# Newton steps between the low parts on GpSimd, and the scaling ahead of VectorE's first chunk, in a fused attention and MLP layer

### What is the reference?

```python
# x: (16, 512, 128), f32; 8 query heads of 128, 2 key/value heads with latents of 32; hidden width 512
x = layernorm(x + attention(x))             # causal attention, not touched by the change
h = silu((x @ w1.T) * w1_s) * ((x @ w2.T) * w2_s)
h = gelu((h @ h1.T) * h1_s)                 # erf form
h = gelu((h @ h2.T) * h2_s)
x = layernorm(x + (h @ w3.T) * w3_s)        # eps 1e-5, over the 128 features
```

### Which lines change?

On GpSimd the Newton rounds of tile t-1, which stood behind the four low parts of tile t+1, now stand between them: low part 0, round 0, low part 1, round 1, low part 2, round 2, low part 3. On VectorE `scale(t - 2)` stands ahead of `b_chunk(t, 0)`, not behind it. No operation is added, dropped or altered.

```diff
@@ GpSimd @@
             def tile(t, par, before, left):
-                if left:
-                    for c in range(FC):
+                for c in range(FC):
+                    if left:
                         a_rest(t + 1, c)
-                if before:
-                    for n in range(NEWTON):
-                        newton(t - 1, n)
+                    if before and c < NEWTON:
+                        newton(t - 1, c)
@@ VectorE @@
             def tile(t, par, before, left):
-                b_chunk(t, 0)
                 if two_before(t):
                     scale(t - 2)
+                b_chunk(t, 0)
                 b_chunk(t, 1)
```

### Where does the old version spend its time?

One profiled execution on the slowest core, in us unless ns is written; L12 is line 12 of the kernel. 1 busy time (PEld: TensorE's weight loads), 2 busy tenths in 40 slices (PEclk: granted clock), 3 DMA queues, 4 the chain that ended last, 5 costly groups with the idle time before them and its releaser, 6 DMA issues.

```text
span 915.9 us, 17799 instructions
## 1 busy us (share of the span) xinstructions
PE 850.8 (93%) x5058; PEld 570.2 (62%) x5058; DVE 632.1 (69%) x1864; ACT 557.4 (61%) x989; POOL 294.2 (32%) x572
## 2 busy tenths in 40 slices
PE   5888899999999999999999779999999999999994
PEld 4454455656656565655654357777777777777772
DVE  3769977778777787787876235666666666666653
ACT  2134656666666766667666466666666666666662
POOL 1022322333323333333233122333333333333332
PEclk9569989999999999999999888999999999999997
DMA  5322422322323223232230000000000000000000
GB/s 157 79 83 61 108 59 73 89 62 67 89 68 87 63 68 87 68 86 64 67 72 21 3 0 1 13 13 12 11 11 11 11 11 11 11 11 11 12 12 23
DMA packets 30162, 42.81 MB, mean 47 GB/s; under 512 B 9776, under 2 KB 10800, under 8 KB 29872
## 3 DMA queue, kind: packets, MB, share of 16 engines
q1 hardware_dynamic: 28928, 41.98, 17.6%
q10 hardware_dynamic: 1200, 0.41, 0.2%
HBM read 12.48 MB, written 4.19 MB: 18 GB/s over the span
## 4 chain that ended last, share of the span: by engine, by line
PE 53%; issue 24%; POOL 12%; DVE 7%; ACT 2%; DMA 1%; POOLq 1%; SPq 1%; DVEq 0%; ACTq 0%
PE bank_max L570 10%; PE bank_s L602 8%; PE bank_pv L623 8%; PE bank_pv L612 8%; POOL qs L478 6%; POOL newton_t L474 4%; PE bank_b L671 3%; PE bank_pv L692 2%; PE bank_pv L693 2%; POOL newton_y L474 2%; PE bank_max L574 2%; PE bank_a L503 1%; PE bank_a L529 1%; PE bank_a L505 1%; PE bank_a L504 1%
## 5 line engine op out<-in xcount | busy, mean ns | idle before, releaser
L836 ACT ACTIVATE probs<-bank_s 128x512 f32<-128x512 f32 (+1 forms) x352 | 183.5, 557 | 152.9 <-PE bank_s L602 150.8
L692 PE MATMUL bank_pv<-qs,h_hi 128*128 128x512 f32 x512 | 206.9, 404 | 2.2 <-POOL qs L478 1.4
L693 PE MATMUL bank_pv<-qs,h_hi 128*128 128x512 f32 x512 | 204.8, 400 | 0.0
L1041 DVE CUSTOM_DVE_ANT_0 bank_max<-bank_max,max_mask 128x384 f32<-128x384 f32 (+1 forms) x256 | 157.7, 637 | 51.5 <-issue 48.0
L570 PE MATMUL bank_max<-ks,qs 96*128 96x256 f32 (+2 forms) x512 | 159.0, 370 | 15.4 <-DVE mx L1037 6.7
L478 POOL TENSOR_TENSOR qs<-probs,qs 128x512 fp32r<-128x512 f32 x64 | 82.6, 1292 | 216.6 <-ACT qs L904 216.5
L909 ACT ACTIVATE tmp<-bank_pv,sh 128x512 f32<-128x512 f32 x128 | 88.0, 688 | 101.3 <-PE bank_pv L693 100.1
L570 PEld LDWEIGHTS bank_max<-ks,qs 96*128 96x128 f32 x512 | 96.8, 201 | 74.4 <-DVE mx L1041 38.6
L602 PE MATMUL bank_s<-qs,ks 98*128 98x512 f32 (+1 forms) x352 | 140.8, 431 | 2.3 <-ACT probs L836 2.2
L441 POOL TENSOR_TENSOR gate<-mean_of 128x1 f32<-128x1 f32 x128 | 25.7, 201 | 341.5 <-ACT probs L836 341.5
L692 PEld LDWEIGHTS bank_pv<-qs,h_hi 128*128 128x128 f32 x512 | 97.6, 191 | 33.5 <-POOL qs L478 9.9
(11 more groups left out here) (176 smaller groups left out, 1352.8 us busy)
## 6 DMA issues: line engine op xcount, KB each, us to landing
qs<-q_hi SPq DMA_DIRECT2D x252, 64.0 KB, 2.0
x_f<-xT_dram SPq DMA_DIRECT2D x32, 256.0 KB, 2.8
qs<-q_lo SPq DMA_DIRECT2D x128, 64.0 KB, 2.0
out_dram<-tmp SPq DMA_DIRECT2D x16, 256.0 KB, 2.0
qs<-nmT SPq DMA_DIRECT2D x64, 8.0 KB, 1.9
tmp<-h1T_dram SPq DMA_DIRECT2D x1, 1024.0 KB, 5.1
tmp<-h2T_dram SPq DMA_DIRECT2D x1, 1024.0 KB, 4.9
tmp<-wqT_dram SPq DMA_DIRECT2D x1, 512.0 KB, 3.4
```

Of the source, the lines that this page charges most:

```text
L692: mm(dst, w_hi, m_hi, start=start, stop=False)
L693: return mm(dst, w_hi, m_lo, start=False, stop=stop)
L836: A(probs_of(j)[:, h:h + n, :], bank_s[k % 2][:, 0:n * width_of[j]].rearrange("p (h t) -> p h t", h=n), ACT.Exp).then_inc(s_exp, 1)
L1041: V.tensor_tensor_reduce(scores, scores, max_mask[:, T - width:T], 1.0, LOWEST, ALU.add, ALU.max, mx[:, at:at + 1]).then_inc(s_mx, 1)
```

### How long did it take before?

| what | before |
|---|---|
| time, median of 3 (lowest to highest) | 916.06 us (915.11 to 916.85) |
| the profiled execution: its time, its span | 917.65 us, 915.9 us |
| busy: TensorE, VectorE, ScalarE, GpSimd | 850.8, 632.1, 557.4, 294.2 us |
| MLP tile, from one `turn_back` to the next (702.14 to 725.09 us) | 22.95 us |
| `turn_back` on TensorE, idle behind `sq` of VectorE, all 16 | 23.5 us |
| first chunk of `b` on TensorE's weight loads, idle behind `qs` of GpSimd at 719.54 us | 0.42 us |
| VectorE idle ahead of `b` 0's low part at 721.68 us | 1.50 us |
| GpSimd's Newton step, undisturbed | 0.20 us, one every 0.28 us |

### Did it help?

Run time stayed within half a per cent, down by 0.32%.

| what | before | after |
|---|---|---|
| time, median of 8 (lowest to highest) | 915.54 us (914.02 to 916.85) | 912.17 us (909.43 to 912.76) |
| ratio, 95% interval | | 0.9968 (0.9955 to 0.9981) |
| span of the profiled execution | 915.9 us | 910.3 us |
| mean MLP tile, from the first to the fourteenth `turn_back` (13 tiles) | 22.86 us (587.83 to 884.97) | 22.48 us (585.66 to 877.93) |

The change makes the kernel 0.32% faster, about 3.4 us, where 9 us were forecast.

The account below looks back on a forecast made before the run. TensorE was taken to set the pace, busy 22.1 of 23.0 us per tile. Hole minus price, 14 x (1.25 - 0.6) = 9 us saved, gave 907 us, range 897 to 919.

Parts of the forecast that it names:

- The hole ahead of turn_back: TensorE's idle time before turn_back's transposes, behind VectorE's scaling of `sq`: would vanish, about 1.25 us per tile, 14 tiles.
- The price: GpSimd's fourth low part comes later, so the next tile's first chunk waits on TensorE: 0.6 us per tile.
- the delay could reach 1.1 us: Fourth low part on GpSimd: each round meets a `ks` subtraction, one step lasting 0.53 us; delays may reach 1.1 us.
- the 0.25 us of delay: Fourth low part on GpSimd: nominally 0.25 us later, from rounds of 1.1 us in gaps of 0.94, 1.42, 0.93.
- The strongest objection: `ks` subtractions stretch GpSimd's long low parts, fourth 2 us late; TensorE loses net 0.75 us per tile, 926 us; slower: 0.18.
- The scaling's place: VectorE scales in its idle 1.50 us ahead of the first chunk, ending two microseconds before TensorE needs it.

### Why was the prediction right in its direction and wrong in its size?

**The hole ahead of turn_back: right.** The prediction said that TensorE's hole ahead of the transposes that turn the norm back (`turn_back`) would vanish, worth 1.25 us per tile. Before, the last product and the first product behind the transposes started 1.89 us apart (723.61 to 725.50), after it 0.59 us (720.25 to 720.84): 1.30 us in this tile, 1.14 us in the neighbouring one, since two kinds of tile alternate; the mean of the two is 1.22 us. In these tiles TensorE no longer waits there at all.

**The price: right in kind, too small. This is the step that failed.** The first chunk of `b` on TensorE waits for the last of four low parts that GpSimd makes, and the Newton rounds now stand ahead of it. The prediction put 0.6 us per tile on this later fourth low part. It came 0.99 us later in one kind of tile (8.17 us behind the first instead of 7.18) and 0.70 in the other. What TensorE lost by it are 0.95 us in one tile (1.33 us between two products that stood 0.38 us apart) and 0.68 us in the next (716.19 - 715.13 - 0.38), 0.81 us in the mean of the two. The net is 1.22 - 0.81 = 0.41 us, and the mean tile shortened by 0.38 us (22.86 to 22.48), where 0.65 us had been forecast. Over the 13 tiles that is 4.9 us. Of the 9.1 us forecast (14 x 0.65) the larger price took 14 x 0.21 = 2.9 us and the slightly smaller hole 0.4; the rest is taken up below.

**Main cause, as the runs show it.** The change traded one wait of TensorE for another nearly as long: for each microsecond that it no longer waits for the scaling, it waits two thirds of one more for the fourth low part, which GpSimd makes behind three Newton rounds. With only the third round moved back behind the fourth low part the kernel took 898.04 us, ratio 0.9808 (0.9779 to 0.9836), and a tile 21.65 us: the whole price gone, the whole gain kept. The 0.83 us between 22.48 and 21.65 is the price, 0.81 as added up above.

**Why the rounds were too long.** The prediction said that steps which meet a subtraction of VectorE last longer, and that the delay could reach 1.1 us; it then took about the middle of what it had worked out. It reckoned with 0.53 us for such a step. Three steps of a tile, one in each round, went from 0.20 us to between 0.52 and 0.72; in the tiles of the larger price all three last 0.64 us or more. In one run VectorE's subtraction for the third layer's low parts (`ks`), which the Newton steps meet, was replaced by an instruction of the same 0.69 us with one input from SBUF, not two; the kernel then computes something else, and TensorE waits once for the four low parts of that layer. There all Newton steps lasted 0.20 us (at most 0.22), the fourth low part came as early as before the change (7.19 us behind the first), and the kernel took 898.61 us, ratio 0.9818 (0.9792 to 0.9844). The rounds themselves fit the idle stretches: the 0.25 us of delay that the prediction took for rounds that meet nothing measured 0.01. The edit changed the form of the instruction together with its inputs, and no run separates these two. The Trainium skill states in "SBUF — State Buffer", section "Who interferes with whom", that a VectorE instruction with two SBUF inputs contends with a GpSimd instruction that reads SBUF, and which of them blocks depends on the order of issue. By that rule the trace agrees in both directions: Newton steps were stretched from 0.20 to 0.7 us when VectorE was first, and VectorE's subtraction from 0.69 to 1.49 us when GpSimd's low part was first.

**The strongest objection: the wrong way round.** The prediction feared that the long low parts of GpSimd would be stretched. All 64 of them lasted 1.27 to 1.31 us, before and after. It was VectorE's subtraction that grew, and in 200 us of this trace TensorE has no wait for VectorE. So nothing of the forecast 0.75 us more per tile came.

**The scaling's place.** The prediction treated both halves as one. With GpSimd's order changed and the scaling left behind the first chunk, the kernel took 910.03 us, ratio 0.994 (0.9919 to 0.996), and a tile 22.46 us, so beside that order the place of the scaling adds nothing. With only the scaling moved it did more than I expected: 909.18 us, ratio 0.9924 (0.9905 to 0.9943), a tile 22.41 us, since the low part of the first chunk no longer meets a Newton step. The two halves don't add up: GpSimd's order closes the whole hole and brings the price, and the scaling's place closes 0.50 us of the same hole in one kind of tile (1.89 to 1.39 between the two products) and 0.44 in the other, without a price.

**What is left of the size.** The profiled executions differ by 5.6 us: 4.9 us in those 13 tiles, 2.2 us ahead of the first of them, and 1.4 us lost behind the last. Of the 2.2 us, 1.9 lie ahead of anything that the change moves: the first product of the first output layer starts at 563.49 us instead of 565.37. That leaves 0.3 us to the change. The lost 1.4 us have a row. The last tile's output layer in the kernel after:
```profile
895.00 0.63 PE L691 MATMUL bank_a<-q_hi,w_hi 128*128 128x512 f32 x1
895.43 0.63 PE L692 MATMUL bank_a<-ks,w_hi 128*128 128x512 f32 x1
```
Its products follow each other every 0.43 us, not 0.23, at the lower of the two clock levels (1.2 GHz; the mean granted clock of 893 to 898 us is 0.66), after 2.80 us without work for TensorE. The kernel before had the same 2.79 us gap and ran its products at 1.00. The profile with GpSimd's half alone shows the low clock there too, those of the three other kernels do not. 4.9 + 0.3 - 1.4 = 3.8 us is close to the measured 3.4, but each of these is one execution, and executions differ by some microseconds ahead of any change: with GpSimd's order alone that first product started at 561.56 us. What sets the clock there was not tested: it stays open.

### What carries over to other kernels?

When work of an engine is moved ahead of a step that another engine waits for, add up the engine's whole list between its inputs with the stretched durations of the steps that will meet the other engine; here rounds of 1.0 us (723.53 to 724.54 in the run with one SBUF input) fitted the gaps and rounds of 1.3 to 1.5 us did not. With the scaling moved in both, moving two of the three rounds was worth 17.6 us and moving all three 3.4. Look at which instructions of VectorE with two SBUF inputs overlap GpSimd's short steps before counting on those steps' shortest time. Try the halves of a change alone: here either one shortened the tile at least as much as both together (22.46 and 22.41 us against 22.48).

### What did the runs show of the hardware that was not expected?

- A short GpSimd step (128x4, 0.20 us) that meets a two-input VectorE instruction ends with it: VectorE from 721.68 to 722.37, the Newton step from 721.71 to 722.43. The other way round a two-input VectorE instruction of 0.69 us lasted 1.49 us behind a GpSimd step of 1.27 us; it ended 0.55 us behind that step (739.29 and 738.74). No run here shows why it lasts that long.
- VectorE's instruction with one input in PSUM and one in SBUF took the same 0.69 us, and none of the 96 Newton steps of GpSimd that started inside one was stretched.
